# Two partial-row products of an expert unit given all 128 rows

## The diff under test

The mask product of the adapters (was 24 rows, at partitions 96 to 119 of Xg) reads a tile PK of its own with 128 rows, of which the first 24 are mask rows and the rest zero; its weights A3 get zeros below too. There is one PK for both parities, and its load waits for the product of the unit before. The last product of the tail (was 64 rows) takes all 128 rows of Xu, whose first 24 are mask rows; the up tail's mask weights go there, and the third-last product no longer carries them. To make room, the buffers adc and adp become two halves of one, adx.

```diff
-        RA = sb("arena_r", 16 * CH + 2 * SPLITW, F32R)
-        FA = sb("arena_f", 13 * CH)
+        RA = sb("arena_r", 17 * CH + 2 * SPLITW, F32R)
+        FA = sb("arena_f", 12 * CH)
...
-        ap, sA, sC, mA, mC, adc, adp = f2[6:13]
+        ap, sA, sC, mA, mC, adx = f2[6:12]
...
-        APK = slice(P - 32, P - 32 + 3 * K)
+        MASKS = slice(0, 3 * K)
...
-                sp.wait_ge(a_mm[n.p], n.same)
-                sp.dma_start(f32(Xg[n.p][APK, :]), packed).then_inc(pka_in[n.p], 16)
+                sp.wait_ge(a_mm[1 - n.p], n.last)
+                sp.dma_start(f32(PK[MASKS, :]), packed).then_inc(pka_in[n.p], 16)
...
-                product(pa, [(A3[APK, n.w, :], Xg[n.p][APK, :])], first=False).then_inc(a_mm[n.p], 1)
+                product(pa, [(A3[:, n.w, :], PK)], first=False).then_inc(a_mm[n.p], 1)
...
-                up = slice(KR, P)
                 product(pC[0:CW, :], [
                     (w(n, 0, QGC, CW), Vg[n.p]), (w(n, 1, QGC, CW, packed), Xg[n.p][packed, :]),
-                    (w(n, 0, QUC, CW), Vu[n.p]), (w(n, 1, QUC, CW, up), Xu[n.p][up, :])],
+                    (w(n, 0, QUC, CW), Vu[n.p]), (w(n, 1, QUC, CW), Xu[n.p])],
                     first=False).then_inc(gC_mm[n.p], 1)
...
                     adapters_high(nxt)
+                    act.wait_ge(soft_out, 64 * NCH)
                 else:
...
-                    copy(adc[0:KR, :], pad[KR:P, :]).then_inc(ad_cp[prev.p], 1)
+                    copy(adx[KR:P, :], pad[KR:P, :]).then_inc(ad_cp[prev.p], 1)
...
-                g_rows(APK, e, A3[:, wp, :], slice(XA, XA + P), a3_ok, bank)
+                dve.wait_ge(a3_clear, 1)
+                g_rows(low, e, A3[:, wp, :], slice(XA, XA + P), bank).then_inc(a3_ok, 1)
...
-                g_rows(high, e, Wt[wp][:, 1, QGA:QGA + P + CW], slice(XGA, XGA + P + CW), g3g_ok, bank)
-                g_rows(low, e, Wt[wp][:, 1, QUB:QUB + P], slice(XUB, XUB + P), g3u_ok, bank)
+                g_rows(high, e, Wt[wp][:, 1, QGA:QGA + P + TAIL], slice(XGA, XGA + P + TAIL), bank).then_inc(g3g_ok, 1)
+                g_rows(low, e, Wt[wp][:, 1, QUC + KR:QUC + CW], slice(XC + KR, XC + CW), bank)
+                g_rows(low, e, Wt[wp][:, 1, QUB:QUB + P], slice(XUB, XUB + P), bank).then_inc(g3u_ok, 1)
...
-                    dve.tensor_tensor(adp[0:KR, :], pad[0:KR, :], adc[0:KR, :], ALU.add).then_inc(ad_sum[n.p], 1)
+                    dve.tensor_tensor(adx[0:KR, :], pad[0:KR, :], adx[KR:P, :], ALU.add).then_inc(ad_sum[n.p], 1)
...
+            pool.memset(f32(A3), 0.0).then_inc(a3_clear, 1)
...
+                    pool.memset(f32(PK), 0.0).then_inc(zeros_ok, 1)
```

More of the change, by code:

```diff
@@ L135, in build @@
         tail2 = sb("tail_hi_lo", CH, F32R)
-        RA = sb("arena_r", 16 * CH + 2 * SPLITW, F32R)
-        FA = sb("arena_f", 13 * CH)
+        RA = sb("arena_r", 17 * CH + 2 * SPLITW, F32R)
+        FA = sb("arena_f", 12 * CH)
         used = 2 * KH * CH + CH + 5 * TT * E + TT * (E + F) + TT * E + 2 * CH + TT * 8 + 2 * TT + 2 * TT * F + KH * CB
-        LEFT = 13 * CH - used - CH
+        LEFT = 12 * CH - used - CH
         (W2s, SGs, SDs, xcs, hSs, sfs) = carve(
@@ L149, in build @@
         sfs = sfs.rearrange("p (s t) -> p s t", s=2)
-        (xc_, hf_, RLs, lg, ex, rep, wsel, z, st, wTs, sS, mS, top, sm, rs, gm, gs, vs, _, sTs) = carve(
-            FA, [KH * CH, KH * CH, CH, TT * E, TT * E, TT * E, TT * E, TT * E, TT * (E + F), TT * E, CH, CH,
-                 TT * 8, TT, TT, TT * F, TT * F, KH * CB, LEFT, CH])
+        (xc_, hf_, RLs, lg, ex, rep, wsel, z, st, wTs, vs, sS, mS, top, sm, rs, gm, gs, _, sTs) = carve(
+            FA, [KH * CH, KH * CH, CH, TT * E, TT * E, TT * E, TT * E, TT * E, TT * (E + F), TT * E, KH * CB, CH, CH,
+                 TT * 8, TT, TT, TT * F, TT * F, LEFT, CH])
         xc = xc_.rearrange("p (k t) -> p k t", k=KH)
@@ L158, in build @@
         invf, invn = ex[:, 0, :], ex[:, 1, :]
[L159 to L165, removed]
+        SDraw = FA[:, 12 * CH - 3 * H:12 * CH]
+        r2 = carve(RA, [CH] * 17 + [2 * SPLITW])
+        Vg, Vu, Xg, Xu, PK = [r2[0], r2[8]], r2[1:3], r2[3:5], r2[5:7], r2[7]
+        Ahi, Alo, Rhi, Rlo = (r2[2 * n + 9:2 * n + 11] for n in range(4))
+        Wt = [W_even[:, :].rearrange("p (s m) -> p s m", s=2), r2[17].rearrange("p (s m) -> p s m", s=2)]
+        f2 = carve(FA, [CH] * 12)
         wexp, wdn, scl = (f2[2 * n:2 * n + 2] for n in range(3))
-        ap, sA, sC, mA, mC, adc, adp = f2[6:13]
+        ap, sA, sC, mA, mC, adx = f2[6:12]
         PS = ctx.enter_context(nc.psum_tensor("ps", [P, 8, CH], F32))
@@ L207, in build @@
         scA, scC, wexp_in, wdn_in, scl_in, pk_in, pka_in = pairs("scA scC wexp_in wdn_in scl_in pk_in pka_in")
-        (foldQ, foldR, piece_hi, piece_lo, adw_hi, adw_lo, g_mm, g_hi, a3_ok, g3g_ok, g3u_ok, zeros_ok) = sems(
-            "foldQ foldR piece_hi piece_lo adw_hi adw_lo g_mm g_hi a3_ok g3g_ok g3u_ok zeros_ok")
+        (foldQ, foldR, piece_hi, piece_lo, adw_hi, adw_lo, g_mm, g_hi, a3_ok, g3g_ok, g3u_ok, zeros_ok, a3_clear) = sems(
+            "foldQ foldR piece_hi piece_lo adw_hi adw_lo g_mm g_hi a3_ok g3g_ok g3u_ok zeros_ok a3_clear")
         def f32(v):
@@ L326, in _ @@
                     sp.wait_ge(wn_ok, NCH)
-                    sp.wait_ge(zeros_ok, 2)
+                    sp.wait_ge(zeros_ok, 3)
                     load_unit(cur)
@@ L733, in _ @@
                     load_silu()
-                    act.wait_ge(zeros_ok, 4)
+                    act.wait_ge(zeros_ok, 5)
                     tail_silu(cur)
@@ L746, in _ @@
                     act.wait_ge(y_mm[prev.p], prev.same)
-                    copy(Rhi[prev.p][0:KR, :], adp[0:KR, :]).then_inc(ad_hi[prev.p], 1)
+                    copy(Rhi[prev.p][0:KR, :], adx[0:KR, :]).then_inc(ad_hi[prev.p], 1)
                     with when(act, t, (16,), more):
@@ L870, in shared_add, with g_rows @@
                 dve.tensor_tensor(yc, yc, pY, ALU.add).then_inc(sy_add, 1)
-            def g_rows(rows, e, out, cols, ok, bank):
+            def g_rows(rows, e, out, cols, bank):
                 dve.wait_ge(g_hi, e + 1)
-                dve.scalar_tensor_tensor(out[rows, :], f32(Gh[rows, cols]), lomask[rows, :], bank[rows, cols],
-                                         ALU.mult, ALU.add).then_inc(ok, 1)
-            low, high = slice(0, 3 * K), slice(KR, KR + 3 * K)
+                return dve.scalar_tensor_tensor(out[rows, :], f32(Gh[rows, cols]), lomask[rows, :], bank[rows, cols],
+                                                ALU.mult, ALU.add)
+            low, high = MASKS, slice(KR, KR + 3 * K)
             def g_adapters(e, wp, bank=pG):
-                g_rows(APK, e, A3[:, wp, :], slice(XA, XA + P), a3_ok, bank)
+                dve.wait_ge(a3_clear, 1)
+                g_rows(low, e, A3[:, wp, :], slice(XA, XA + P), bank).then_inc(a3_ok, 1)
             def g_gate_up(e, wp, bank=pG):
                 dve.wait_ge(piece_lo, e * PIECES + PIECES)
-                g_rows(high, e, Wt[wp][:, 1, QGA:QGA + P + CW], slice(XGA, XGA + P + CW), g3g_ok, bank)
-                g_rows(low, e, Wt[wp][:, 1, QUB:QUB + P], slice(XUB, XUB + P), g3u_ok, bank)
+                g_rows(high, e, Wt[wp][:, 1, QGA:QGA + P + TAIL], slice(XGA, XGA + P + TAIL), bank).then_inc(g3g_ok, 1)
+                g_rows(low, e, Wt[wp][:, 1, QUC + KR:QUC + CW], slice(XC + KR, XC + CW), bank)
+                g_rows(low, e, Wt[wp][:, 1, QUB:QUB + P], slice(XUB, XUB + P), bank).then_inc(g3u_ok, 1)
             def phase1(c, first, last):
@@ L984, in _ @@
                     dve.wait_ge(ad_lo[1 - n.p], n.last)
-                    dve.tensor_tensor(adp[0:KR, :], pad[0:KR, :], adc[0:KR, :], ALU.add).then_inc(ad_sum[n.p], 1)
+                    dve.tensor_tensor(adx[0:KR, :], pad[0:KR, :], adx[KR:P, :], ALU.add).then_inc(ad_sum[n.p], 1)
                     dve.wait_ge(ad_sum[n.p], n.now)
                     dve.wait_ge(wdn_in[n.p], n.same * 16 + 16)
-                    dve.tensor_tensor(adp[0:KR, :], adp[0:KR, :], wdn[n.p][0:KR, :], ALU.mult).then_inc(adp_ok[n.p], 1)
+                    dve.tensor_tensor(adx[0:KR, :], adx[0:KR, :], wdn[n.p][0:KR, :], ALU.mult).then_inc(adp_ok[n.p], 1)
                     dve.wait_ge(ad_hi[n.p], n.now)
-                    dve.tensor_tensor(Rlo[n.p][0:KR, :], adp[0:KR, :], f32(Rhi[n.p][0:KR, :]), sub
+                    dve.tensor_tensor(Rlo[n.p][0:KR, :], adx[0:KR, :], f32(Rhi[n.p][0:KR, :]), sub
                                       ).then_inc(ad_lo[n.p], 1)
@@ L999, in _ @@
                 if prev is None:
-                    dve.wait_ge(zeros_ok, 4)
+                    dve.wait_ge(zeros_ok, 5)
                 with when(dve, t, (16,), more):
@@ L1125, in _ @@
             pool.memset(sC, 0.0).then_inc(zeros_ok, 1)
-            pool.wait_ge(zeros_ok, 4)
+            pool.wait_ge(zeros_ok, 5)
             for prev, cur, nxt, (t, j), more in steps(pool):
```

## The program it belongs to

```python
def _fused_linear(x, W, qa, qb, scale, w):
    out = x @ W.T
    a = jnp.einsum('th,krh->tkr', x, qa)
    b = jnp.einsum('tkr,khr->tkh', a, qb)
    mix = jnp.einsum('tkh,tk->th', b, w)
    return out + scale[None, :] * mix

def expert(muW, gW, gqa, gqb, gs, uW, uqa, uqb, us, dW, dqa, dqb, ds, w):
    xe = x + w @ muW.T                       # w: 8 mask weights a token
    gate = jax.nn.silu(_fused_linear(xe, gW, gqa, gqb, gs, w))
    up = _fused_linear(xe, uW, uqa, uqb, us, w)
    return _fused_linear(gate * up, dW, dqa, dqb, ds, w)

y = jnp.einsum('fth,tf->th', outs, scalar)
```

## Baseline

| | |
|---|---|
| time, median of 3 (lowest, highest) | 979.88 us (977.13, 980.68) |
| span of the profiled execution | 974.5 us |
| TensorE products busy | 929.7 us (95%), 3,748 products |
| TensorE busy, 400 to 600 us | 198.93 us, granted clock 1.00 |
| VectorE, ScalarE, GpSimd busy | 738.6 (76%), 591.8 (61%), 392.2 us (40%) |
| VectorE L966 (add to y), L952 (weighting), mean | 1,214 ns, 688 ns |
| VectorE L958, L960, L985, mean | 1,746 ns, 703 ns, 683 ns |
| last store of group rows issued (L278) | 190.22 us |
| first silu of a gate block begins (L755) | 191.27 us |

### One profiled run, no edit

One profiled execution on the slowest core, in us unless ns is written; L12 is line 12 of the kernel. 1 busy time (PEld: TensorE's weight loads), 2 busy tenths in 40 slices (PEclk: granted clock), 3 DMA queues, 4 the chain that ended last, 5 costly groups with the idle time before them and its releaser, 6 DMA issues.

```text
span 974.5 us, 15054 instructions
## 1 busy us (share of the span) xinstructions
PE 929.7 (95%) x3748; PEld 676.5 (69%) x3748; DVE 738.6 (76%) x1018; ACT 591.8 (61%) x940; POOL 392.2 (40%) x323
## 2 busy tenths in 40 slices
PE   4898999899999999999999999999999999999996
PEld 3676666577777777777777777777777777777774
DVE  6799897577777777777777777777777777777775
ACT  3666666566656665666666665666666666666663
POOL 4666764433333333333333333333333333332221
PEclk9999999999999999999999999999999999999999
DMA  6200112422232224222322232223222322212223
GB/s 218 92 22 22 39 28 69 134 77 67 70 129 64 67 67 130 67 66 67 130 67 66 66 121 69 66 72 118 68 69 73 118 67 67 75 58 67 74 84 142
DMA packets 39791, 78.77 MB, mean 81 GB/s; under 512 B 4640, under 2 KB 6048, under 8 KB 39776
## 3 DMA queue, kind: packets, MB, share of 16 engines
q1 hardware_dynamic: 39200, 78.43, 27.1%
q10 hardware_dynamic: 576, 0.17, 0.1%
HBM read 70.06 MB, written 8.52 MB: 81 GB/s over the span
## 4 chain that ended last, share of the span: by engine, by line
PE 71%; DVE 9%; issue 7%; ACT 6%; POOL 4%; DMA 1%; DVEq 0%; SPq 0%; POOLq 0%; ACTq 0%
PE ps L356 71%; ACT arena_r L580 3%; POOL arena_r L1092 1%; DVE arena_r L958 1%; POOL arena_r L1097 1%; ACT arena_f L580 1%; ACT L642 1%; ACT arena_f L615 1%; DVE arena_f L831 1%; POOL arena_f L1042 1%; DVE arena_f L780 1%; DVE arena_r L1018 1%; DVE arena_f L1007 1%; DVE arena_f L1016 1%; DVE arena_f L985 1%
## 5 line engine op out<-in xcount | busy, mean ns | idle before, releaser
L580 ACT ACTIVATE arena_r<-arena_f 64x512 fp32r<-64x512 f32 (+4 forms) x490 | 310.3, 636 | 188.4 <-DVE arena_f L1007 97.2
L356 PE MATMUL ps<-h_split,arena_r 128*128 (+3 forms) x1056 | 277.4, 402 | 2.7 <-DVE h_split L824 2.4
L1131 POOL TENSOR_TENSOR arena_f<-arena_f 128x512 f32<-128x512 f32 x64 | 83.2, 1300 | 439.7 <-ACT arena_f L725 439.7
L356 PE MATMUL ps<-arena_r 128*128 128x512 f32 (+3 forms) x880 | 236.3, 403 | 9.8 <-DVE arena_r L807 5.0
L356 PEld LDWEIGHTS ps<-h_split,arena_r 128*128 128x128 f32 (+1 forms) x1056 | 192.2, 186 | 60.0 <-issue 13.7
L356 PEld LDWEIGHTS ps<-arena_r 128*128 128x128 f32 (+3 forms) x880 | 163.2, 188 | 63.8 <-issue 20.4
L356 PE MATMUL ps<-h_split,W_even 128*128 (+3 forms) x768 | 206.3, 404 | 0.3 <-DVE a_packed L875 0.3
L356 PE MATMUL ps<-arena_r,W_even 128*128 128x512 f32 (+5 forms) x640 | 172.0, 401 | 0.0
L356 PEld LDWEIGHTS ps<-h_split,W_even 128*128 128x128 f32 (+1 forms) x768 | 139.9, 186 | 44.6 <-issue 11.2
L356 PEld LDWEIGHTS ps<-arena_r,W_even 128*128 128x128 f32 (+5 forms) x640 | 118.9, 186 | 41.6 <-issue 12.6
L580 ACT ACTIVATE arena_f<-ps 64x512 f32<-64x512 f32 (+2 forms) x96 | 55.3, 576 | 126.3 <-PE ps L356 112.9
(11 more groups left out here) (97 smaller groups left out, 856.3 us busy)
## 6 DMA issues: line engine op xcount, KB each, us to landing
arena_f<-soft_scratch SPq DMA_DIRECT2D x128, 256.0 KB, 3.5
arena_r<-packed_scratch SPq DMA_DIRECT2D x192, 48.0 KB
arena_f<-soft_scratch SPq DMA_DIRECT2D x64, 128.0 KB
raw<-in_raw SPq DMA_DIRECT2D x8, 996.0 KB, 5.0
y<-in_xT SPq DMA_DIRECT2D x8, 512.0 KB, 4.0
out_T<-y SPq DMA_DIRECT2D x8, 512.0 KB, 3.5
packed_scratch<-arena_r SPq DMA_DIRECT2D x24, 128.0 KB
scales<-in_scale SPq DMA_DIRECT2D x8, 368.0 KB, 3.7
```

The source lines that it names most:

```text
L356: mm = pe.matmul(out, lhsT, rhs, start=first and n == 0, stop=last and n == len(parts) - 1)
L580: return act.activation(out, in_, ACT.Copy)
L1131: pool.tensor_tensor(sC, sC, scl[cur.p], ALU.mult).then_inc(scC[cur.p], 1)
```

## Measured

The edit saved 2.8% of the run time.

The changed kernel takes 951.16 us (950.38 to 952.74) against 979.88 us: 28.7 us less, ratio 0.9716 with a 95% interval of 0.9694 to 0.9738. Its profiled execution has a span of 949.4 us.

The account below looks back on a forecast made before the run. TensorE's weight-load cadence was taken to bound the unit stage, with the gain capped by a loop over VectorE, ScalarE and TensorE. 979.9 - 40 (units) + 2.5 (start wait, memsets, extra products) = 942 us, range 934 to 954.

Parts of the forecast that it names:

- A product at the cadence saves 0.75 us of TensorE's own unit: Unit stage: 48 products take 11.18 us at the weight-load cadence, not 11.93; about 0.75 us sits at the two changed products.
- The gain is capped by a loop over VectorE, ScalarE and TensorE: Unit stage: a loop closing once per unit takes 11.3 to 11.5 us, just above TensorE's 11.18.
- the terms 9.55, 1.21 and 0.69 us: Loop: pad sum to gated product's low half 9.55, VectorE's add to y 1.21, weighting 0.69; given as 11.3 to 11.5.
- 0.63 us over 63 units: Unit stage: likeliest period 11.3 us, so 0.63 us saved in each of 63 units, 40 us off.
- ScalarE's wait for the stores costs about 2 us at the start: First step: ScalarE waits for the last group rows' stores, issued at 190.2 us; its silu began at 191.3; about 2 us.
- The memsets and the eight extra mask-row products cost under 1 us: Extra work the change adds: memsets and eight mask-row products, together under 1 us.
- The rival, a pad sum that takes 1.75 us because it reads two partition halves: VectorE's pad sum at 1.75 us instead of 0.68: loop about 12.4 us, time about 1,011 us; chance of slower 0.03.
- The single mask buffer: Mask product's input: the buffer is free half a unit before its load is issued, so it costs nothing.

## Review

### Why the prediction was right, and where its gain was too large

The measured 951.16 us lies in the range of 934 to 954, and the direction was right; the likeliest value, 942, was 9 us too low: a gain of 37.5 us was forecast and 28.7 came.

**The main cause.** TensorE's weight loads ran at one per 0.233 us, except around two products of each unit, of 24 and of 64 rows, whose load began only about 0.36 us after the load before it had ended, as if it had to wait for the running product, and the load behind them was late too. Each cost 0.38 us a unit. Given 128 rows, both run at the cadence, with no more work. Proof: with the adapters' product alone put back at 24 rows an ordinary unit took 11.57 us, with the tail product alone at 64 rows 11.56, with both at 128 rows 11.38, before the change 11.95. It is the rows and neither the place nor the buffer: 24 rows at partitions 0 to 23 in a tile of their own cost what they had cost at 96 to 119; 64 rows cost the same (963.4 us), and 72 rows nothing (950.7 us, like 128). These three runs changed the adapters' product alone; the tail product had 128 rows in them. The Trainium skill, TensorEngine Tiling (Array Packing), section Tiling Modes, lists row modes of 128, 64 and 32 rows and says that changing the mode drains TensorE; the trace agrees with that, 0.36 us idle at 24 and 64 rows, and at 72, 88 and 128 rows only the usual 0.04 to 0.06. That a plain product of 64 rows or fewer changes the mode is an inference; the runs show the step, not its mechanism.

**Point by point.**

- "A product at the cadence saves 0.75 us of TensorE's own unit": right. In the one kernel in which nothing else bound, with GpSimd's first scaling cut short, an ordinary unit took 11.17 us, 0.78 less than before.
- "The gain is capped by a loop over VectorE, ScalarE and TensorE": right, and it is what kept the time above 940. The loop runs from the pad sum (VectorE's addition of the down adapter's two halves) to VectorE's last low half of the unit, and from there to the next pad sum. Its size was taken too small: the terms 9.55, 1.21 and 0.69 us add up to 11.45, yet 11.3 was taken. It measured 11.38 in ordinary units (9.64 + 1.78 = 11.42 in the unit read). With GpSimd's first scaling cut short the loop no longer bound and the unit fell to 11.17.
- "0.63 us over 63 units": this is the step that failed, in its second factor above all. By this product the units were to give 39.7 us; they gave 28.5. Of the missing 11.2 us, 3.2 lie in the 40 units away from a change of expert and from the end, which gained 0.55 each. The 21 units around the seven changes of expert gained only 0.31 each, which is 6.7 us. The last two units gained nothing, 1.3 us. At each change VectorE also makes the next expert's mask weights inside the loop (0.83 us before, 0.94 after), so in one unit of each three the loop was longer than TensorE's work already before: TensorE stood for VectorE 0.54 us there before and 1.21 after. Quicker products only lengthened that wait. With GpSimd's scaling cut short the 21 units gained 15.1 us in place of 6.5.
- "ScalarE's wait for the stores costs about 2 us at the start": right in kind, under-sized. ScalarE stood 3.10 us, and the first unit came 3.2 us later than before. With the wait moved to the end of ScalarE's first step the first unit came 3.9 us earlier than with the change as made, 3.3 of them by the wait, and the kernel took 948.55 us. With the change as made TensorE also stood for 4.13 us there and its granted clock was 0.52 over 196 to 203 us, while it was 1.00 with the wait moved; the first interval between units took 12.04 us against 11.32.
- "The memsets and the eight extra mask-row products cost under 1 us": borne out as far as it can be read. The extra instruction is 0.11 us at each of seven changes, some 0.8 us.
- The rival, a pad sum that takes 1.75 us because it reads two partition halves: it did not come. The pad sum took 683 ns before and after.
- The single mask buffer: costs nothing, as forecast; in the profile after, the weight load of the product that reads it comes after the usual 0.05 us in ordinary units.

### What to carry to other kernels

Where weight loads run back to back, look for an isolated product whose load idles with "issue" as its reason: if it has 64 rows or fewer among products of more, pad it with zero rows to 72 or above, which cost TensorE nothing here (rows between 65 and 71 were not run). Multiply the saving only by the units in which TensorE really sets the pace; close each loop over the other engines for the ordinary unit and for the one at a change of stage, where TensorE may be waiting already. When buffers are merged for room, look at what wait comes along with them and put it directly ahead of the first write that needs it.

### What the runs showed of the hardware

A single product of 24 or 64 rows among products of 88 to 128 rows cost 0.38 us in all: its load began 0.36 us after the load before it ended, and the next one 0.24 us after that. 24 and 64 rows cost the same, 72 rows cost nothing. Several such products in a row were not run.

VectorE's subtraction of 64x512 that writes the other partition half, with both inputs in SBUF, was not slow by that shift. It takes 1.78 us while GpSimd's scaling, which starts 0.06 us ahead of it, runs for 1.29 us; with that scaling cut to 0.33 us it takes 0.81, and the same kind of subtraction in the other direction 0.69. So it stands until GpSimd is done, and then takes some 0.5 us. The first step of the kernel before shows it without any edit. There the slow one (L958) begins 0.29 us ahead of the scaling and takes 0.69 us, and the one behind it (L960), 0.70 us on average, begins inside the scaling and takes 1.68:

```profile
201.38 0.69 DVE L958 TENSOR_TENSOR arena_r<-arena_f,arena_r 64x512 fp32r<-64x512 f32 x1
...
201.67 1.56 POOL L1131 TENSOR_TENSOR arena_f<-arena_f 128x512 f32<-128x512 f32 x1 [6.14 <-ACT arena_f L725]
...
202.10 1.68 DVE L960 TENSOR_TENSOR arena_r<-arena_f,arena_r 64x512 fp32r<-64x512 f32 x1
```

The Trainium skill, SBUF — State Buffer, section Who interferes with whom, says that a VectorE instruction with two SBUF inputs contends with a GpSimd instruction that reads SBUF, that the ports they share are an exclusive lock, and that the order of issue decides who blocks; the trace agrees, with 1.78 us behind the scaling and 0.69 ahead of it. This collision made the loop longer than TensorE's work: with the scaling cut short, and the scale left out of the result, the kernel took 933.75 us against 951.16.
